# Layers' ends of a patch-FFT convolution kernel: the last half slabs multiply by an exchanged spectrum, and the last slab pair is added to x together

## The chip, the cores and the metric

The kernel runs on the 8 cores of one Trainium2 chip. Each core computes one image of the batch of 8, and no core talks to another. The metric is the time on the device in microseconds (us) of the slowest of the eight cores.

## The reference

x is (8, 48, 64, 64). Four blocks follow one another, each on a group-normalised x (16 groups of 3 channels), each added to x:

```python
x = x + L0(_gn(x))      # channel attention
x = x + L1(_gn(x)); x = x + L2(_gn(x))
x = x + L3(_gn(x))      # recurrent scans over rows, then over columns
# L1 and L2:
hidden = conv1x1(x, w_hidden) + b_hidden                  # 48 -> 288
q, k, v = split(depthwise3x3(hidden, w_dw) + b_dw, 3)     # 96 channels each
q_fft, k_fft = rfft2(q in 8x8 patches), rfft2(k in 8x8 patches)
out = irfft2(q_fft * k_fft)                               # circular convolution in each patch
normed = (out - mean_c) / sqrt(var_c + eps) * gamma + beta  # over the 96 channels of a pixel
return conv1x1(v * normed, w_out) + b_out                 # 96 -> 48
```

## The kernel before

An image stays in SBUF as `x_rows`: partitions 0 to 63 hold the upper 32 rows, 64 to 127 the lower 32 (48 channels and 16 repeated ones in each half). It is worked in 8 **slabs** of 8 rows (512 pixels, 4 **blocks** of 128 pixels); even slabs lie in the upper partitions, odd ones in the lower, and slabs 2e and 2e+1 form **pair** e, one `x_pair(e)` of 128 partitions x 512.

Every engine has its instruction list written out by hand, for l = 0, 1 (the reference's L1 and L2), in a loop `for o in range(SLABS)` and a tail behind it; semaphores are all that orders the engines among one another. In the loop each slab is handled at several stages by several engines at a time: convolution of slab o, spectra and products of slab o-1, projection of slabs further back. The last slab (7) is cut in two **half slabs** of two blocks, called pieces i = 7 (`FIRST_HALF`) and i = 8 (`SECOND_HALF`); so there are 9 pieces in a layer (`PIECES`).

A piece goes through these steps, in order:

- PE: convolution passes (L897, L905) into `ps_qkv`; ACT `save_qkv` (L1250, L1251) to `qk_now` and `v_ring`.
- PE `spectrum` (L915): one fp32 matmul with `whole_dft` for q, one for k. A real FFT of a patch is kept as 64 real numbers, 32 "real" ones on one half of the partitions and 32 "imaginary" ones on the other. Each fp32 matmul is two records (passes) in the trace.
- ACT `save_xs`: q's spectrum to SBUF in three copies (L1258 to L1260): the imaginary half once, the real half twice.
- DVE `multiply`: four operations (L1644, L1645, L1648, L1650): two cross products of 64 partitions into `other`, one product of 128 into `joined`, and `joined += other`.
- PE `inverse` (L923): one matmul of `inverse_dft` with `joined`.
- DVE `stats`, `moments` (L1655, L1661), ACT `root`, DVE `scale_shift`: mean and 1/std of each pixel; ACT `normalise` (L1270) to `z`; POOL `gain` (L658, L660) multiplies by gamma and v. For the last half slab DVE does it all itself: `centre_last` (L1678) and `gain_last` (L1686 to L1694).
- PE `turn` (L933, transposes), ACT `save_yt` (L1278), PE `project` (L941 for slabs 0 to 5, with a `split_yt` (L1699) on DVE before; L944 for slab 6 and the two half slabs).
- DVE `residual` (L1705): projection plus bias plus x, back into `x_rows`, for one slab of 64 partitions at a time. When a pair is whole, `new_stats` (L1631) takes its channel statistics.

Behind the tail a layer closes with `channels` (L1400), the aggregate of all pairs' statistics, from which the next layer's norm and weights are made: nothing of the next layer's first convolution can start before it. Behind layer l = 1 it is the norm ahead of the scans, which are a chain of small steps and fill the rest of the span.

`res_done` counts residuals, `out_done` projections, `prod_done` and `joined_done` operations of `multiply`, `f_done` spectra, `inv_done` inverses. `LOADS` is a list of weight loads that POOL issues during the attention block (L616); ACT waits for all of them at one place (before L1216, L1217) and PE before the first `weight_norm`.

## Time and profile before

| | us |
|---|---|
| median of 3 runs | 395.58 (395.06 to 398.26) |
| the profiled execution's own time | 394.95 |
| its span on the slowest core (2) | 393.1 |
| span of core 5, the second slowest | 393.0 |
| spans of the eight cores | 389.4 to 393.1 |
| PE, DVE, ACT, POOL busy on core 2 | 362.7, 283.2, 185.1, 181.7 |

The time is that of the slowest core, and the span runs from its first to its last instruction. Times in the rows below count from the start of the span of the core that they belong to. PEclk is the share of TensorE's full clock (2.4 GHz) that was granted in a stretch; 0.5 is 1.2 GHz.

### The profile page before, as it was taken

How to read it: one execution, taken by the hardware profiler on the slowest of the kernel's cores; microseconds unless marked ns; L12 is line 12 of the kernel's file. 1: busy time of each engine (PE TensorE's matmuls, PEld its weight loads, DVE VectorE, ACT ScalarE, POOL GpSimd, SP SyncE). 2: the span in 40 equal slices, each digit the busy share in tenths (PEclk: the TensorE clock that was granted, in tenths of full speed). 3: DMA queues.
4: the chain of work that ended last, by engine and by line, in shares of the span. 5: the costliest groups of instructions: out<-in, count | busy, mean ns of one | idle time of the engine just before them, and what ended most of it. 6: DMA issues, size and time to landing. Idle time of an engine off the chain costs nothing.

```text
span 393.1 us, 13515 instructions; the slowest of 8 cores (389.4 to 393.1 us)
## 1 busy us (share of the span) xinstructions
PE 362.7 (92%) x5087; PEld 324.0 (82%) x5087; DVE 283.2 (72%) x1274; ACT 185.1 (47%) x522; POOL 181.7 (46%) x414
## 2 busy tenths in 40 slices
PE   3589999897999998997999996999999999999996
PEld 3579995786888874896888882899999989999995
DVE  5865736867877887737776768577777787777775
ACT  3767457744666665454655565582134461111110
POOL 7235740404333364213433365255555545556774
PEclk9999999998999995599999999689999999999999
DMA  5767544452232310144232100000000000000101
GB/s 144 205 156 166 125 93 149 95 110 59 59 57 59 58 17 2 41 92 82 59 57 60 16 0 3 4 3 4 4 5 4 3 4 5 3 4 9 31 24 33
DMA packets 15188, 20.69 MB, mean 53 GB/s; under 512 B 8441, under 2 KB 9497, under 8 KB 15090
## 3 DMA queue, kind: packets, MB, share of 16 engines
q1 hardware_dynamic: 13200, 14.69, 17.3%
q0 software_dynamic: 1552, 4.77, 5.3%
q8 instruction: 40, 0.66, 0.7%
q10 hardware_dynamic: 370, 0.35, 0.4%
q14 instruction: 26, 0.21, 0.2%
HBM read 6.94 MB, written 0.79 MB: 20 GB/s over the span
## 4 chain that ended last, share of the span: by engine, by line
PE 35%; POOL 19%; DVE 17%; issue 17%; DMA 6%; ACT 4%; SPq 1%; POOLq 1%; DVEq 0%; ACTq 0%
POOL below L725 18%; PE bank L897 8%; PE bank L820 7%; PE bank L915 4%; PE bank L923 3%; DVE joined L1650 3%; DMA taps<-xh 2%; PE bank L905 2%; DMA x_rows<-in_x 2%; DVE other L1645 2%; PE bank L933 2%; PE bank L941 2%; PE bank L780 2%; DVE joined L1648 2%; DMA taps_c<-taps 1%
## 5 line engine op out<-in xcount | busy, mean ns | idle before, releaser
L988 PE MATMUL bank<-fronts,w_part 112*128 112x32 bf16 x2274 | 117.0, 181 | 1.7 <-DVE fronts L1823 0.7
L725 POOL TENSOR_TENSOR below<-fronts 112x64 f32<-112x64 f32 (+1 forms) x256 | 74.9, 293 | 63.1 <-DVE fronts L1823 56.2
L988 PEld LDWEIGHTS bank<-fronts,w_part 112*128 112x128 bf16 x2274 | 91.5, 97 | 4.7 <-DVE fronts L1823 1.4
L897 PE MATMUL bank<-w_conv,taps 128*128 128x288 f32 x504 | 81.9, 308 | 0.0
L1010 PE MATMUL bank<-fronts,w_part 112*128 112x64 bf16 (+1 forms) x1155 | 80.1, 196 | 0.0
L1823 DVE TENSOR_TENSOR fronts<-bank,below 112x32 f32<-112x32 f32 x508 | 76.7, 188 | 2.1 <-PE bank L988 0.6
L897 PEld LDWEIGHTS bank<-w_conv,taps 128*128 128x128 f32 x504 | 71.2, 190 | 4.4 <-ACT v_ring L1251 0.4
L1010 PEld LDWEIGHTS bank<-fronts,w_part 112*128 112x128 bf16 x1155 | 57.9, 98 | 0.0
L652 POOL TENSOR_TENSOR z<-z,gains 128x384 f32<-128x384 f32 x12 | 12.4, 1034 | 76.2 <-ACT z L1270 76.2
L1250 ACT COPY qk_now<-bank 128x192 f32<-128x192 f32 x64 | 21.1, 331 | 28.9 <-PE bank L905 25.9
L1044 PE MATMUL bank<-fronts,one_part 112*128 112x128 bf16 (+3 forms) x196 | 33.4, 227 | 0.3 <-DVE fronts L1823 0.3
L820 PE MATMUL bank<-w_att,taps 128*128 128x288 f32 x196 | 27.6, 297 | 0.0
L820 PEld LDWEIGHTS bank<-w_att,taps 128*128 128x128 f32 x196 | 26.1, 188 | 0.0
L915 PE MATMUL bank<-qk_now,whole_dft 128*128 128x384 f32 (+1 forms) x72 | 23.8, 452 | 0.1
L1360 ACT COPY cols_in<-bank 48x64 f32<-48x64 f32 (+1 forms) x68 | 15.8, 233 | 17.1 <-PE bank L1044 15.8
L905 PE MATMUL bank<-w_conv,taps_c 128*128 128x288 f32 x112 | 23.4, 296 | 0.4 <-DMA taps_c<-taps 0.4
L1270 ACT ACTIVATE z<-bank,ln_shift,ln_rstd 128x96 f32<-128x96 f32 x60 | 21.3, 443 | 0.9 <-DVE ln_shift L1669 0.9
L923 PE MATMUL bank<-joined,eye_and_inverse 128*128 128x384 f32 (+1 forms) x36 | 15.6, 518 | 6.2 <-DVE joined L1650 5.7
L1705 DVE SCALAR_TENSOR_TENSOR x_rows<-bank,b_out,x_rows 64x512 f32<-64x512 f32 (+1 forms) x18 | 12.3, 685 | 11.4 <-PE bank L941 8.7
L1655 DVE BATCH_NORM_STATS2 bank<-bank 128x6 f32<-128x96 f32 x64 | 12.4, 259 | 9.3 <-PE bank L923 9.3
L1815 DVE TENSOR_TENSOR fronts<-bank,rows_in 112x32 f32<-112x32 f32 x63 | 12.1, 192 | 9.5 <-PE bank L988 2.9
L905 PEld LDWEIGHTS bank<-w_conv,taps_c 128*128 128x128 f32 x112 | 17.7, 188 | 0.6 <-DMA taps_c<-taps 0.6
(233 smaller groups left out, 642.6 us busy)
## 6 DMA issues: line engine op xcount, KB each, us to landing
taps<-xm SPq DMA_DIRECT2D x20, 160.0 KB, 2.4
taps<-xh SPq DMA_DIRECT2D x35, 80.0 KB, 2.2
taps<-xm SPq DMA_DIRECT2D x21, 63.0 KB, 2.2
taps_c<-taps SPq DMA_DIRECT2D x14, 80.0 KB, 2.5
taps_c<-taps SPq DMA_DIRECT2D x14, 72.0 KB, 2.6
raw<-in_raw_small SPq DMA_DIRECT2D x1, 720.0 KB, 7.0
raw<-in_taps SPq DMA_DIRECT2D x1, 720.0 KB, 9.0
raw<-in_raw_small POOLq DMA_DIRECT2D x1, 720.0 KB, 4.5
```

What stands on the lines that cost most here:

```text
L725: pool.tensor_tensor(below[0:SPAN, s % BELOWS, at:, :], fronts[0:SPAN, s % FRONTS, at:2, 1:1 + U], upper(s, at, 2 - at)[:, :, 1:1 + U], AL ...
L820: mm = pe.matmul(ps_att[b % QKV_BANKS][:, 0:6 * C], att_pixels(p, o % SLOTS, k), flat(w_att[:, p]), start=(p == 0), stop=(p == ATT_PASSES ...
L897: pe.matmul(ps_qkv[b % 2][:, 0:3 * CQ], pass_pixels(p, slot_of(l + 1, o), b), w_conv[:, p, :], start=(p == 0), stop=False)
L905: mm = pe.matmul(ps_qkv[b % 2][:, 0:3 * CQ], pass_pixels(p, slot_of(l + 1, o), b), w_conv[:, p, :], start=False, stop=(p == PASSES - 1))
L915: pe.matmul(spectrum_out(i, n), whole_dft[:, :], qk_now[:, o % 2, blk, c0:c0 + CQ], start=True, stop=True).then_inc(f_done, 1)
L923: pe.matmul(inverse_out(i)[:, span(i, CQ)], inverse_dft, joined[:, span(i, CQ)], start=True, stop=True).then_inc(inv_done, 1)
L988: mm = pe.matmul(out, w_part[part][0:SPAN, 3 * way + du, :], front[:, :, du:du + U], start=first and du == 0, stop=last and du == 2, skip_ ...
L1010: pe.matmul(rest_out(m, part, len(piece)), w_part[order][0:SPAN, 3 * way_to(m - LAG * part) + du, :], front[:, :, du:du + U], start=order ...
L1044: mm = pe.matmul(sum_bank(run_, i)[:, (s - at) * U:(s - at + here) * U].rearrange("p (n u) -> p n u", u=U), one_part[0:SPAN, :], upper(s, ...
L1250: act.copy(qk_now[:, o % 2, k, :], ps[:, 0:2 * CQ])
L1270: act.activation(z[:, slab_of(i) % 2, k, :], inverse_out(i)[:, k * CQ:(k + 1) * CQ], ACT.Identity, bias=ln_shift[:, k:k + 1], scale=ln_rst ...
L1823: dve.tensor_tensor(fronts[0:SPAN, m % FRONTS, part, 1:1 + U], ps[0:SPAN, at:at + U], below[0:SPAN, (m - LAG) % BELOWS, part - 1, :], ALU. ...
```

## The change

It touches the two half slabs (pieces 7 and 8) and slab 6, in both layers:

- **Products.** For a half slab, `spectrum` has a third matmul: k once more, with a DFT matrix whose two halves are exchanged, into a bank of its own (`swapped_out`). `save_xs` is then one copy of q's spectrum (128 partitions), `multiply` two operations of 128 partitions (`joined` = q x k, `other` = q x exchanged k), and `inverse` two matmuls that accumulate: one matrix for `joined`, one for `other`, signs and the addition within the matrices. The constants are a new load, `half_dft` (128 x 3 x 128 fp32).
- **Order.** ACT: `save_xs` of piece 7 ahead of slab 6's `root`; the last `save_qkv` between the second and third of slab 6's four `normalise` operations; piece 7's `normalise` ahead of slab 6's `save_yt`. DVE: for slab 6 `scale_shift` ahead of `split_yt` of slab 5; `new_stats` of pair 2 behind `gain_last`. PE: `inverse` of piece 8 ahead of `turn` of slab 6.
- **The last pair.** Slab 6's projection is two matmuls of 256 columns into two banks, and each half slab's projection goes to the other 64 partitions of one of these banks. So `residual` of slab 6 (64 x 512) and of the two half slabs (64 x 256 each) become two `last_residual` of 128 x 256, each with statistics of its 256 columns behind it, and the last pair has two entries in `x_stats`, of which the aggregate takes one more.

```diff
+        def swapped_out(i):
+            return ps_f[3 - 2 * (i % 2)][:, 0:BLOCKS // 2 * CQ]
+        def last_out(n):
+            return (ps_out, ps_o)[n][:, SLAB // 2 * n:SLAB // 2 * (n + 1)]
...
+            (half_dft[:, :, :], d["half_dft"])]
...
             def spectrum(l, i):
...
+                if i >= FIRST_HALF:
+                    pe.wait_ge(prod_done, products_to(l, i))
+                    pe.matmul(swapped_out(i), half_dft[:, 0, :], qk_now[:, o % 2, blk, CQ:2 * CQ], start=True, stop=True).then_inc(swap_done, 1)
             def inverse(l, i):
...
-                pe.matmul(inverse_out(i)[:, span(i, CQ)], inverse_dft, joined[:, span(i, CQ)], start=True, stop=True).then_inc(inv_done, 1)
+                    pe.wait_ge(prod_done, products_to(l, i) + 1)
+                    pe.matmul(out, half_dft[:, 1, :], joined[:, at], start=True, stop=False)
+                    pe.wait_ge(prod_done, products_to(l, i) + 2)
+                    pe.matmul(out, half_dft[:, 2, :], other[:, at], start=False, stop=True).then_inc(inv_done, 1)
...
+                elif i == LATE:
+                    pe.wait_ge(yt_ready, i + l * PIECES + 1)
+                    for n in range(2):
+                        mm = pe.matmul(last_out(n)[0:HALF, :], w_outT[l][0:CQ, :], whole_turned(i)[:, SLAB // 2 * n:SLAB // 2 * (n + 1)], start=True, stop=True)
...
-                    mm = pe.matmul(turn_out(i)[0:HALF, span(i, 128)], w_outT[l][0:CQ, :], whole_turned(i), start=True, stop=True)
+                    mm = pe.matmul(last_out(i - FIRST_HALF)[HALF:128, :], w_outT[l][0:CQ, :], whole_turned(i), start=True, stop=True)
...
                 spectrum(l, SECOND_HALF)
+                inverse(l, SECOND_HALF)
                 turn(l, SLABS - 2)
-                inverse(l, SECOND_HALF)
...
             def save_xs(l, i):
...
+                if i >= FIRST_HALF:
+                    act.wait_ge(prod_done, products_to(l, FIRST_HALF))
+                    act.copy(q_real[:, span(i, CQ)], spectrum_out(i, 0)).then_inc(xs_ready, 1)
+                    return
...
+                    if o == SLABS - 1:
+                        save_xs(l, FIRST_HALF)
                     run(root, l, o - 1)
                     if o == SLABS - 1:
-                        save_xs(l, FIRST_HALF)
-                        normalise(l, SLABS - 2)
+                        normalise(l, SLABS - 2, slice(0, 2))
                     if o != 1:
                         run(save_qkv, l, o, 3)
 
+                normalise(l, SLABS - 2, slice(2, BLOCKS))
                 save_xs(l, SECOND_HALF)
                 root(l, FIRST_HALF)
+                normalise(l, FIRST_HALF)
                 save_yt(l, SLABS - 2)
-                normalise(l, FIRST_HALF)
                 root(l, SECOND_HALF)
...
-                    act.wait_ge(res_done, SLABS - 1)
+                    act.wait_ge(res_done, RESIDUALS)
...
+                if i >= FIRST_HALF:
+                    dve.wait_ge(xs_ready, m + 1)
+                    dve.wait_ge(f_done, 2 * m + 2)
+                    dve.wait_ge(inv_done, FIRST_HALF + l * PIECES)
+                    dve.tensor_tensor(joined[:, at], q_real[:, at], k_freq, ALU.mult).then_inc(prod_done, 1)
+                    dve.wait_ge(swap_done, i - FIRST_HALF + 2 * l + 1)
+                    dve.tensor_tensor(other[:, at], q_real[:, at], swapped_out(i), ALU.mult).then_inc(prod_done, 1)
+                    return
...
+            def last_residual(l, n):
+                dve.wait_ge(out_done, FIRST_HALF + n + l * PIECES + 1)
+                at = slice(SLAB // 2 * n, SLAB // 2 * (n + 1))
+                to = x_pair(PAIRS - 1)[:, at]
+                dve.scalar_tensor_tensor(out=to, in0=last_out(n), scalar=b_out[l], in1=to, op0=ALU.add, op1=ALU.add).then_inc(res_done, 1)
+                dve.wait_ge(res_done, LATE + n + l * RESIDUALS + 1)
+                dve.bn_stats(x_stats[:, PAIRS - 1 + n, :], to).then_inc(x_stat, 1)
...
                 gain_last(l)
-                residual(l, SLABS - 2)
-                residual(l, FIRST_HALF)
-                residual(l, SECOND_HALF)
-                new_stats(l, SLABS - 1)
+                new_stats(l, SLABS - 3)
+                last_residual(l, 0)
+                last_residual(l, 1)
```

## Rows read from the trace of the kernel before

**Rows 1.** Busy time by stretch, core 2: layers' ends, and what follows the first.

```profile
core 2: us, PE busy (x) PEld busy (x) DVE busy (x) ACT busy (x) POOL busy (x), PEclk, DMA share, GB/s
143.10:157.80 14.70, 12.89 (x56) 7.36 (x54) 12.03 (x42) 8.89 (x25) 5.69 (x11) 0.71 0.01 2
157.80:169.90 12.10, 11.81 (x74) 10.40 (x73) 8.50 (x16) 5.28 (x9) 3.76 (x8) 0.65 0.18 38
233.36:247.02 13.66, 10.67 (x56) 6.42 (x54) 11.66 (x41) 7.07 (x21) 6.92 (x10) 0.92 0.02 4
```

**Rows 2.** The same columns: core 4 at the first end; core 5 at both.

```profile
141.02:154.24 13.22, 9.72 (x56) 5.82 (x54) 11.83 (x42) 8.87 (x25) 5.70 (x11) 1.00 0.01 2
154.24:165.13 10.89, 10.03 (x72) 8.84 (x73) 8.40 (x16) 5.27 (x9) 2.84 (x6) 0.84 0.16 37
...
143.14:157.21 14.07, 11.07 (x56) 6.66 (x54) 11.82 (x41) 8.89 (x25) 5.69 (x11) 0.88 0.01 2
232.47:246.95 14.48, 12.75 (x56) 7.12 (x54) 11.66 (x42) 7.07 (x21) 6.90 (x10) 0.73 0.02 4
```

**Rows 3.** Timeline of core 4, first end, first half slab: start, duration (us), instructions.

```profile
143.83 0.40 PE L941 MATMUL bank<-yt_hi,w_out 96*64 96x512 f32 x1
...
144.74 0.59 PE L923 MATMUL bank<-joined,eye_and_inverse 128*128 128x192 f32 x2 [0.52 <-DVE joined L1650]
...
145.37 0.62 PEld L915 LDWEIGHTS bank<-qk_now,whole_dft 128*128 128x128 f32 x4 [0.33 <-ACT v_ring L1251]
145.37 0.92 PE L915 MATMUL bank<-qk_now,whole_dft 128*128 128x192 f32 x4
...
146.00 0.31 ACT L1258 COPY q_imaginary<-bank 64x192 f32<-64x192 f32 x1 [0.68 <-PE bank L915]
```

**Rows 4.** The same timeline, second half slab up to its last product.

```profile
147.23 0.35 DVE L1648 TENSOR_TENSOR joined<-q_real,bank 128x192 f32<-128x192 f32 x1
...
147.35 0.61 PE L933 MATMUL bank<-eye_and_inverse,z 128*96 128x128 f32 x4 [1.06 <-POOL z L660]
...
148.00 0.58 ACT L1278 COPY yt_whole<-bank 96x512 f32<-96x512 f32 x1 [0.71 <-PE bank L933]
...
148.03 0.59 PE L923 MATMUL bank<-joined,eye_and_inverse 128*128 128x192 f32 x2
...
148.48 0.75 ACT L1270 ACTIVATE z<-bank,ln_shift,ln_rstd 128x96 f32<-128x96 f32 x2
...
150.04 0.59 POOL L660 TENSOR_TENSOR z<-z,v_ring 128x192 f32<-128x192 f32 x1
150.16 0.81 DVE L1690 SCALAR_TENSOR_TENSOR z<-z,ln_rstd,gains 128x96 f32<-128x96 f32 x2
...
151.01 0.36 DVE L1694 TENSOR_TENSOR z<-z,v_ring 128x192 f32<-128x192 f32 x1
```

**Rows 5.** The same timeline, tail; and the page's group of channel statistics.

```profile
151.78 1.17 PE L944 MATMUL bank<-yt_whole,w_outT 96*64 96x256 f32 x4
...
152.46 1.01 DVE L1705 SCALAR_TENSOR_TENSOR x_rows<-bank,b_out,x_rows 64x256 f32<-64x256 f32 x2 [0.44 <-PE bank L944]
...
153.51 0.69 DVE L1631 BATCH_NORM_STATS2 x_stats<-x_rows 128x6 f32<-128x512 f32 x1
...
L1655 DVE BATCH_NORM_STATS2 bank<-bank 128x6 f32<-128x96 f32 x64 | 12.4, 259 | 9.3 <-PE bank L923 9.3
```

**Rows 6.** Timeline of core 2, first end, at half clock: the last projections.

```profile
154.55 1.97 PE L944 MATMUL bank<-yt_whole,w_outT 96*64 96x256 f32 x4
```

**Rows 7.** Core 2: last weight load's issue, the cast that awaits them, landing times.

```profile
47.66 0.55 POOL L616 DMA_DIRECT2D weight_groups<-in_weight_groups  x1
...
53.32 1.15 ACT L1217 CAST w_part<-w_scan 112x1152 bf16<-112x1152 f32 x1
...
raw<-in_taps POOLq DMA_DIRECT2D x1, 576.0 KB, 8.2
...
gains<-in_gains POOLq DMA_DIRECT2D x1, 192.0 KB, 3.1
```

More of the change, by code:

```diff
@@ L56 @@
 SUM = 4
[L57 removed]
+SELF, PAIRED, PRODUCTS, HALF_PRODUCTS = 4, 30, 3, 2
 PASSES, TAPS, ATT_PASSES = 11, 9, 7
@@ L910, in spectrum @@
                 pe.wait_ge(qkv_ready, BLOCKS * (o + l * SLABS) + blk.stop)
-                wait(pe, prod_done, PRODUCTS * (i + l * PIECES - 1))
+                wait(pe, prod_done, products_to(l, i - 1) if i else products_to(l, 0) - HALF_PRODUCTS * l)
                 if l == 0 and i == 0:
@@ L1759, in _ @@
                     run(moments, l, o - 1)
-                    run(split_yt, l, o - 2)
-                    run(scale_shift, l, o - 1)
+                    if o < SLABS - 1:
+                        run(split_yt, l, o - 2)
+                        run(scale_shift, l, o - 1)
+                    else:
+                        scale_shift(l, o - 1)
+                        split_yt(l, o - 2)
                     if o == SLABS - 1:
```

40 lines of the change are left out of this document (24 added, 16 removed).

## Prediction, made before the changed kernel was run

> **What bounds the kernel now.** I read the spans and clocks of all cores first, then the chain of waits of the slowest core around its two layers' ends, then the timeline of these ends on a core at full clock, because the change touches nothing else. No engine is the bound there: the work of the last slabs goes round PE, ACT, DVE and POOL in turn. From the first pixel statistics of slab 6 to the aggregate that releases the next layer, a core whose clock stays up takes 13.22 us, in which DVE is busy for 11.83 and PE for 9.72 [rows 2]; core 2 takes 14.70 at its first end, with a granted clock of 0.71, and 13.66 at its second, with 0.92 [rows 1]. So an end has two versions: at full clock a ring of short dependent steps, at half clock (1.2 GHz) a tail in which PE's fp32 matmuls are late. I work out both, on core 4's first end (full clock, times of that core) and then on core 2's tail.
>
> **First half slab (piece 7).** Removed: two of ACT's three copies, 0.31 each [rows 3], and two of DVE's four operations (the two that stay are like the product of 0.35 at 147.23 [rows 4]). Added on PE: a third spectrum matmul and a second inverse matmul. An inverse matmul is two passes in 0.59 and two spectrum matmuls are four in 0.92 [rows 3], so one matmul more costs 0.33. DVE's products end some 0.4 earlier, not 0.8, since `split_yt` now stands between `scale_shift` and them. But PE gains nothing: it has 0.33 more ahead of the projection of slab 5, whose last matmul started at 143.83, and the old inverse waited only 0.52 for the products (144.74) [rows 3]. 0.52 - 0.33 lets the new one start 0.19 earlier, and its second matmul makes the result 0.14 later; if PE runs it back to back with the projection, the result is 0.14 earlier. I take 0.
>
> **Second half slab's spectra.** They started at 145.37 after 0.33 of waiting for ACT's last copy to `v_ring` [rows 3]. That copy moves ahead of two of the four `normalise` operations, so the wait goes: 0.3 earlier. What is moved behind it, two operations of slab 6, ends 0.12 later because it now also follows both copies of `save_qkv`; POOL's slab 6 and its `turn` (147.35 [rows 4]) go 0.12 later with it.
>
> **Second half slab's products.** The first of three copies started at 146.00 [rows 3]; one copy now ends at 145.70 + 0.31 = 146.0, where DVE is still ending `moments`. The exchanged spectrum is the third matmul on PE and lands at about 146.17. Products: 146.00 to 146.35 and 146.39 to 146.74. The inverse's first matmul runs beside the second product, the second starts at 146.78 and needs 0.59: result at 147.37. Before, it started at 148.03 [rows 4], result 148.62, held by the products and by slab 6's `turn`, which it now precedes. **1.25 earlier.** PE has issued it by 147.2, before `turn` is ready at 147.47, so this wait in PE's queue holds up nobody; each 0.1 by which it came later than 147.4 would hold up slab 6's whole path by 0.1.
>
> **Piece 7 on ACT and POOL.** `normalise` (148.48, 0.75 [rows 4]) need no longer wait for slab 6's `save_yt`: 147.07 to 147.82. POOL's two operations then end at 149.21, not at 150.63 (150.04 + 0.59 [rows 4]): 1.42 earlier.
>
> **The last gain.** `save_yt` of slab 6 (148.00, 0.58 [rows 4]) is 0.12 later: 148.12 to 148.70. Behind it on ACT stands the `root` of the last half slab, ready long before; this is the new wait, and DVE's `gain_last` is who waits for it. Root 148.98, reciprocal 149.17, two gains, product: 150.14, against 151.37 (151.01 + 0.36 [rows 4]). **1.23 earlier.** The two gains took 0.81 with POOL's operation of 0.59 beside them [rows 4], where DVE's second, alone, took 0.31; now POOL is done at 149.21, just as they start, so I count 0.55. If they meet after all, 0.26 of the 1.23 is lost. The Trainium skill (GPSIMD Engine Reference, Specifications) says that GpSimd's SBUF interface is shared with VectorE where a VectorE instruction has two SBUF inputs; by that rule the overlap is full price here, since both inputs of these gains lie in SBUF, and the trace's first gain agrees.
>
> **Tail at full clock.** Slab 6's projection is as many columns as before. The four last passes of projection took 1.17 from 151.78 [rows 5]; with `turn` of the last half 1.23 earlier and piece 7's projection ahead of it, the second half slab's result comes at 151.80 instead of 152.95 (1.15). Before, what followed was a residual of 0.48 and statistics of 512 columns of 0.69 [rows 5]. Now DVE's own queue decides: first residual from 151.32, its statistics, second residual, its statistics. Statistics of 256 columns aren't in the trace; 96 cost 0.26 and 512 cost 0.69 [rows 5], so between these, on the straight line 0.43. 151.32 + 0.51 + 0.34 + 0.51 + 0.46 gives the aggregate at 153.14: **1.10 earlier than 154.24**. The bounds of the statistics (0.26 to 0.69) make it 1.4 to 0.6. Slab 6's residual (0.74) disappears, pair 2's statistics (0.69) take its place ahead of the first `last_residual`, covered because DVE waits there until 151.3 anyhow. ACT's halo copy needs both residuals now, where it needed slab 6's alone; behind it stand the 0.72 cast and a copy, done by 154.0, and ACT is next asked for the weights' root at about 154.9: free, with 0.9 of cover.
>
> **Tail at half clock.** There PE sets the end: slab 6's projection of 1.97 from 148.2 on, `turn` of both halves (0.21 a pass) behind it, then the last projections, 1.97 for four passes from 154.55 on core 2 [rows 6]. The last half's product no longer decides, and these projections come only 0.5 earlier. With the shorter statistics behind them (0.27) the end gains **0.78**.
>
> **Elsewhere.** The new constants are one DMA more on POOL's queue, 192 KB, behind the last load issued at 47.66 for 0.55; the like load of gains landed after 3.1 [rows 7]. 48.2 + 0.6 + 3.1 = 51.9 is ahead of ACT's cast at 53.32 [rows 7] by 1.4: nothing. POOL's squares are 0.55 later, and their readers come some 6 us behind. An aggregate of 30 numbers instead of 24: under 0.05.
>
> **Sum.** On core 2 the first end is at half clock for most of its tail (0.78), the second only in its last 2 us (1.05): 1.8, so its span becomes 391.3 and the profiled execution's 394.95 becomes 393.1. That execution is 0.63 below the median of the runs. **395.58 - 1.85 = 393.7.** With the bounds of the statistics, of the shared port and of piece 7's inverse (which reaches the end only where POOL's path decides), a layer brings 0.4 to 1.4: 392.8 to 394.8.
>
> **Rivals.**
> *The clock stays up (15%).* Behind the second spectra PE is idle for 1.06 until `turn` [rows 4], and on core 2 the clock fell to half from 1.0 there and stayed so over the next stretch, 12.10 us where core 4 took 10.89 [rows 1, 2]. The change fills this hole with a matmul and two inverses. If that keeps the clock, core 2 would gain 2.6 and 1.5 at its ends and 1.2 behind the first. Core 5 would then be the slowest: 14.07 and 14.48 [rows 2] become 12.12 each, 393.0 - 4.3 = 388.7, and the median 391.2. Against it: core 4's clock stayed up over the same hole, and idle times of 0.7 to 1 remain further on. The Trainium skill (TensorE: Matmul & The Clock Gate, What's actually happening) says that the gate follows how busy PE has recently been; by that rule a denser end speaks for this rival.
> *The ring gives less than it should (18%).* If the products, which never were late on PE for piece 7, are also not what is late for piece 8, or the moved steps give back what the shorter ones bring (the new order on ACT puts `root` behind a copy), the products do nothing for the time. Then only the last pair pays, 0.4 an end: 394.8. For it: half clock already takes 0.3 of the 1.1.
> *The new load is late, slower (5%).* It would have to land 4.5 us after its issue's end for ACT to stand at its cast, with `save_v` and the attention's folds queued behind it. From then on it costs one for one. At the 8.2 that a load of the same queue took [rows 7] it lands at 57.0, 3.7 late, and the time is 393.7 + 3.7 = 397.4. Against it: that load had 576 KB.
>
> **How the numbers follow.** The forecast has 58%, the rivals 15, 18 and 5, and 4% are left to anything else, slower or faster. The range leaves out half of the clock's rival and the slower one: 391.7 to 395.4. This kernel's measurement tells 1% (3.96 us) from no change. Faster by over 1% is under 391.6, nearly the whole of the clock's rival reaching that far: 10%. Slower by over 1% needs a load later than any of that size: 2%.
>
> **What the profile after should show.** Aggregate less first statistics of slab 6: 12.1 on a core at full clock, 13.9 at half clock. One ACT copy and two DVE products per half slab, the last inverse ahead of slab 6's `turn`; statistics of 256 columns at about 0.43; ACT's root for the last half slab directly behind `save_yt`; the stretch behind an end, and the scans, as before. I'm wrong if PE waits between the last inverse and `turn` of slab 6 with POOL long done, if `gain_last` starts later than 8.2 us into an end at full clock, or if the clock of the slowest core differs.

## The result, and the profile after

The changed kernel takes **390.15 us** (median of 4 runs, 389.81 to 390.98), the kernel before, on the same chip, 395.32 (4 runs, 393.35 to 398.26): ratio **0.987**, 95% interval 0.983 to 0.991. That is 5.2 us faster where I had forecast 1.85, and 1.6 us under the lower end of the range. The profiled execution took 389.82.

I compare by stages: first statistics of slab 6 to the aggregate (an end); aggregate to the first copy of the next layer, or to the first scan step; the rest. These are means over the eight cores of the profiled execution, in us.

```
                                   before    after
up to the first end's start        141.95   141.53
first end                           13.90    12.08
behind it, to the first copy        11.58    11.67
middle, to the second end's start   63.81    63.67
second end                          13.93    12.08
behind it, to the first scan step    4.34     3.67
scans                              141.64   141.63
the 16 ends                 13.21 - 14.70   12.07 - 12.10
ends with half clock in them           12        0
```

The gain lies in the two ends and in the weights' norm behind the second, and there in two kinds. An end that had full clock before went from 13.22 to 12.08: two ends bring **2.28**. And no end has half clock any more: 12 of 16 had it, and the mean end was 0.69 longer than one at full clock, so this brings **1.39** at the ends and **0.67** behind the second, where five cores had 4.76 and now all have 3.67. Sum 4.3 of the 4.8 by which the mean span of these two executions fell; most of the rest lies ahead of the first end, which nothing here touches. The windows of core 4 (stretch, its length, busy time and number of instructions of each engine, granted clock, DMA share, GB/s; both ends, and what follows each):

```profile
142.34:154.43 12.09, 10.39 (x66) 7.49 (x64) 10.02 (x38) 6.81 (x20) 5.70 (x11) 1.00 0.01 2
154.43:166.30 11.87, 11.22 (x72) 9.93 (x73) 8.53 (x16) 6.12 (x11) 3.73 (x8) 0.71 0.19 39
230.00:242.10 12.10, 10.39 (x66) 7.50 (x64) 10.04 (x38) 5.83 (x17) 6.91 (x10) 1.00 0.01 2
242.10:245.80 3.70, 2.60 (x35) 2.18 (x35) 2.13 (x11) 1.37 (x3) 0.38 (x1) 1.00 0.02 7
```

and of core 5, the core that the rival *the clock stays up* made the slowest (both ends, and behind the second):

```profile
141.78:153.87 12.09, 10.38 (x66) 7.49 (x64) 10.04 (x38) 6.82 (x20) 5.69 (x11) 1.00 0.01 2
229.00:241.08 12.08, 10.37 (x66) 7.48 (x64) 10.03 (x38) 5.84 (x17) 6.90 (x10) 1.00 0.01 2
241.08:244.74 3.66, 2.60 (x35) 2.18 (x35) 2.09 (x11) 1.32 (x3) 0.37 (x1) 1.00 0.02 6
```

The reader is to see the column with 1.00 four times at the ends, where [rows 1] has 0.71 and 0.92 and core 5 in [rows 2] 0.88 and 0.73. Half clock is still in the stretch behind the first end, in six of eight cores (0.71 on core 4). It costs 1 us there, but what such a core loses the middle gives back: its length is 63.1 to 63.9 in those six cores and 64.2 to 64.4 in the two without (*Both holes filled* below has what sets the two stages together).

The cores also lie closer together. Means and ratios leave out executions in which the chip was in a slower state, longer by some per cent whatever the kernel; over the others the mean span fell from 390.72 to 386.56, by 4.16, and the slowest core's excess over the mean from 2.46 to 1.69, which would be another 0.77 of the time. This second part is uncertain: three other sets of executions of the kernel before had an excess of 2.0 to 2.1, and the changed kernel without its last pair's part has 2.1. In the profiled execution of before, the two slowest cores, 2 and 5, were the ones with the longest ends (28.36 and 28.55 for both ends together).

The first end of core 4 after, from the inverse of piece 7 to the aggregate; what answers to [rows 3 to 5]. Its end begins at 142.34, where [rows 3] counts from 141.02, so 1.32 is to be taken off for a comparison:

```profile
146.04 0.49 PE L947 MATMUL bank<-other,half_dft 128*128 128x192 f32 x2
...
146.37 0.81 PE L931 MATMUL bank<-qk_now,whole_dft 128*128 128x192 f32 x4
...
146.89 0.32 ACT L1286 COPY q_real<-bank 128x192 f32<-128x192 f32 x1 [0.57 <-PE bank L931]
...
147.33 0.35 DVE L1679 TENSOR_TENSOR joined<-q_real,bank 128x192 f32<-128x192 f32 x1
...
147.56 1.00 POOL L676 TENSOR_TENSOR z<-z,v_ring 128x384 f32<-128x384 f32 x1
147.60 0.35 DVE L1681 TENSOR_TENSOR other<-q_real,bank 128x192 f32<-128x192 f32 x1
...
148.06 0.52 DVE L1711 SCALAR_TENSOR_TENSOR ln_shift<-ln_mv,ln_rstd 128x2 f32<-128x2 f32 x1
...
148.23 0.49 PE L947 MATMUL bank<-other,half_dft 128*128 128x192 f32 x2
148.61 0.75 ACT L1302 ACTIVATE z<-bank,ln_shift,ln_rstd 128x96 f32<-128x96 f32 x2 [0.99 <-DVE ln_shift L1711]
...
148.71 0.61 PE L957 MATMUL bank<-eye_and_inverse,z 128*96 128x128 f32 x4
...
149.84 0.30 ACT L1296 ACTIVATE ln_std<-ln_mv,eps 128x2 f32<-128x2 f32 x1
...
150.18 0.59 POOL L676 TENSOR_TENSOR z<-z,v_ring 128x192 f32<-128x192 f32 x1
150.37 0.74 DVE L1732 SCALAR_TENSOR_TENSOR z<-z,ln_rstd,gains 128x96 f32<-128x96 f32 x2
...
151.15 0.36 DVE L1736 TENSOR_TENSOR z<-z,v_ring 128x192 f32<-128x192 f32 x1
...
152.60 0.48 DVE L1755 SCALAR_TENSOR_TENSOR x_rows<-bank,b_out,x_rows 128x256 f32<-128x256 f32 x1 [0.49 <-PE bank L972]
...
153.12 0.43 DVE L1757 BATCH_NORM_STATS2 x_stats<-x_rows 128x6 f32<-128x256 f32 x1
153.46 0.47 DVE L1755 SCALAR_TENSOR_TENSOR x_rows<-bank,b_out,x_rows 128x256 f32<-128x256 f32 x1
...
153.96 0.43 DVE L1757 BATCH_NORM_STATS2 x_stats<-x_rows 128x6 f32<-128x256 f32 x1
...
154.43 0.29 DVE L1434 BATCH_NORM_AGGREGATE chan_mv<-x_stats 128x2 f32<-128x30 f32 x1
```

### The profile page after: what moved, and what is told of

Read it like the earlier page. It is cut to its first block, busy times and chain, and to the rows that moved or that the text cites. A ratio compares the mean times of both kernels' runs of the same rounds, so it can differ in the third digit from the quotient of the medians.

```text
span 387.7 us, 13538 instructions; the slowest of 8 cores (384.0 to 387.8 us)
## 1 busy us (share of the span) xinstructions
PE 355.5 (92%) x5107; PEld 320.4 (83%) x5107; DVE 279.0 (72%) x1266; ACT 182.8 (47%) x514; POOL 183.3 (47%) x415
## 4 chain that ended last, share of the span: by engine, by line
PE 45%; DVE 17%; issue 11%; POOL 11%; DMA 7%; SPq 5%; ACT 4%; POOLq 1%; DVEq 0%; ACTq 0%
PE bank L1016 10%; POOL below L741 10%; PE bank L913 9%; PE bank L1038 5%; PE bank L931 4%; DMA taps<-xh 3%; PE bank L836 3%; PE bank L941 3%; DVE joined L1692 2%; SPq L508 2%; PE bank L921 2%; PE bank L965 2%; DMA x_rows<-in_x 2%; PE bank L1072 2%; DVE joined L1690 1%
## 5 line engine op out<-in xcount | busy, mean ns | idle before, releaser
L1038 PE MATMUL bank<-fronts,w_part 112*128 112x64 bf16 (+1 forms) x1155 | 81.1, 198 | 0.0
L913 PE MATMUL bank<-w_conv,taps 128*128 128x288 f32 x504 | 80.9, 306 | 0.0
L1876 DVE TENSOR_TENSOR fronts<-bank,below 112x32 f32<-112x32 f32 x508 | 75.8, 188 | 2.1 <-PE bank L1016 0.6
L913 PEld LDWEIGHTS bank<-w_conv,taps 128*128 128x128 f32 x504 | 70.3, 188 | 4.4 <-ACT v_ring L1279 0.4
L1405 ACT COPY cols_h<-bank 112x128 f32<-112x128 f32 (+1 forms) x16 | 4.2, 265 | 29.0 <-PE bank L1072 29.0
L941 PE MATMUL bank<-joined,eye_and_inverse 128*128 128x384 f32 x28 | 12.2, 519 | 5.7 <-DVE joined L1692 5.2
```

Source lines behind the costliest of these rows:

```text
L913: pe.matmul(ps_qkv[b % 2][:, 0:3 * CQ], pass_pixels(p, slot_of(l + 1, o), b), w_conv[:, p, :], start=(p == 0), stop=False)
L941: pe.matmul(out, inverse_dft, joined[:, at], start=True, stop=True).then_inc(inv_done, 1)
L1038: pe.matmul(rest_out(m, part, len(piece)), w_part[order][0:SPAN, 3 * way_to(m - LAG * part) + du, :], front[:, :, du:du + U], start=order ...
L1876: dve.tensor_tensor(fronts[0:SPAN, m % FRONTS, part, 1:1 + U], ps[0:SPAN, at:at + U], below[0:SPAN, (m - LAG) % BELOWS, part - 1, :], ALU. ...
```

## Experiments

Fourteen more kernels. A **hole** is a time in an end in which PE stands idle. Each ratio is against executions of the kernel before that ran beside that kernel (median 394.4 to 394.9), so it is not the quotient of two times of the table. Beside the time I give three numbers from each profile: what an end takes at full clock, how many of the 16 ends have half clock in them, and **T**, the mean over the eight cores from the first end's start to the last instruction, which leaves out the 140 us ahead of the first end; these differ from one profile to the next by up to 1.8 us. T is 249.20 before and 244.80 after. The last three columns come from one execution per kernel.

```
                                  us      ratio (95%)             end   half    T
before                          395.32    1                      13.22   12  249.20
after                           390.15    0.987 (0.983-0.991)    12.08    0  244.80
before, first hole filled       394.72    0.999 (0.996-1.003)    13.22    4  247.65
before, both holes filled       391.31    0.992 (0.989-0.995)    13.23    0  246.17
before + last pair              394.59    0.999 (0.996-1.002)    13.28   14  248.87
before + order                  399.86    1.013 (1.010-1.016)    14.09   15  254.51
after without order             393.36    0.998 (0.995-1.001)    12.80   11  247.34
  the same, a hole filled       391.5     0.991 (0.987-0.994)    12.82    0  246.19
after without last pair         389.88    0.990 (0.987-0.994)    12.09    0  244.67
after, turn ahead of inverse    393.1     0.995 (0.992-0.998)    12.94    0  246.50
after, save_yt ahead            393.05    one run                13.22   11  248.47
  the same, a hole filled       392.68    one run                13.22    0  247.12
after, more filler              389.18    0.988 (0.984-0.991)    12.08    0  243.55
  the same, without last pair   389.6     0.987 (0.985-0.990)    12.09    0  243.76
after, late last copy, timed    389.17    0.988 (0.985-0.990)    11.87    0  244.34
  the same, more filler         389.2     0.986 (0.985-0.988)    11.87    0  243.17
```

### Is it the hole? The clock alone

**First hole filled**, the kernel before with small matmuls where PE waits for POOL behind the second spectra (the 1.06 at 147.35 in [rows 4]). `keep_busy(n)` issues n matmuls of a constant bf16 tile of 128 x 128 whose result nobody reads, some 0.06 us each; the kernel before has such filler already in other waits:

```diff
                 spectrum(l, SECOND_HALF)
+                keep_busy(14)
                 turn(l, SLABS - 2)
```

> The kernel before with 14 small bf16 matmuls (0.055 us each) behind the second half slab's spectra, so that PE does not stand idle for 1.06 us there; nothing else changed. Theory H (this hole is where the clock is lost): no core is at half clock in an end, all ends take 13.2 us instead of 13.2 to 14.7, the time falls by some 1.5 to 3 us. Theory D (the whole end is too thin, or it is chance from run to run): at least a third of the 16 ends still has a fall, as 13 of 16 have before, and the time stays within 1 us.

The falls went from 12 (not 13, as the expectations have it) to 4, between what the two theories had said, but the time hardly moved: 394.72. Core 0, first and second end:

```profile
141.29:155.53 14.24, 11.97 (x70) 7.48 (x68) 11.81 (x42) 8.88 (x25) 5.69 (x11) 0.88 0.01 2
...
230.92:244.14 13.22, 10.50 (x70) 6.66 (x68) 11.66 (x41) 7.05 (x21) 6.92 (x10) 1.00 0.01 3
```

Where the clock falls answers why some are left. Before, 7 of the 12 falls begin 6.1 to 6.7 us into an end, where that hole closes (6.3) or just behind, and 5 begin at 10.2 to 11.4, 0.5 to 1.7 us behind a second one: 0.98 us at 8.7, between slab 6's projection and the turn of piece 7. Core 4 before, first end (it begins at 141.02):

```profile
150.69 0.42 PE L933 MATMUL bank<-eye_and_inverse,z 128*96 128x128 f32 x2 [0.98 <-POOL z L660]
```

With the first hole filled none begins at 6, and all four at 10.4 to 10.6. In this execution two cores lost some 4 us ahead of their first end, at 146 instead of 142, so its time says less than T, 1.55 down. Over all executions the mean span fell by 0.75 only (390.72 to 389.97), and the slowest core's excess over it rose from 2.46 to 3.18; why it rose is not shown.

**Both holes filled**: the same 14 matmuls in the second too.

```diff
                 project(l, SLABS - 2)
+                for _ in range(14):
+                    pe.matmul(ps_f[1][:, 0:128], one_part[:, :], one_part[:, :], start=True, stop=True)
                 turn(l, FIRST_HALF)
```

> The kernel before, with nothing of the change, and 14 small matmuls on TensorE in each of the two long holes of a layer's end (behind the second spectra, 1.06 us; between slab 6's projection and piece 7's turn, 0.98 us). Theory A, the clock falls by how much of the end TensorE idles in all: idle time in an end goes from 3.37 to about 1.7 us, all 16 ends stay at full clock and take 13.2 us, the stretch behind the first end gets no shorter; mean span of the eight cores 1.4 to 2 us under that of the kernel before (about 389), which is then the clock's part of the change alone. Theory B, it hangs on something else that the change does (its products or its order): 4 to 12 of 16 ends still show half clock, mean span within 0.8 us of before.

```profile
141.12:154.34 13.22, 11.38 (x84) 7.43 (x82) 11.82 (x41) 8.87 (x25) 5.70 (x11) 1.00 0.01 2
154.34:165.24 10.90, 9.03 (x72) 7.59 (x73) 8.40 (x16) 5.27 (x9) 2.85 (x6) 1.00 0.17 39
228.57:241.79 13.22, 11.38 (x84) 7.43 (x82) 11.67 (x42) 7.05 (x21) 6.90 (x10) 1.00 0.01 1
```

This is core 2, the slowest of [rows 1]: its first end, what follows, and its second end. At the ends theory A came out: 16 ends of 13.2 at full clock, with not one step of the kernel's own work changed, and **3.1 us of time gained** (391.31 against 394.41 in the same comparison; T 3.03 down). I had expected 1.4 to 2 on the mean span, which fell by 3.0. The ends give 1.4 and the norm behind the second 0.4; this **1.8 is the clock's part**. Another 1.1 comes from the stretch behind the first end with the middle (74.25 instead of 75.4), where theory A had expected nothing.

Some 20 us behind the first aggregate PE waits for `joined`: 0.4 to 0.9 in six cores of the kernel before, 0.2 to 1.0 in all eight of the changed one, and not at all here. The traces lead from this wait to a transfer. `joined` is late because DVE's `taps` ahead of it waits for the second of two transfers `taps<-xh`, which is issued 12.2 to 12.5 us behind the aggregate in every kernel. Queue q8 brings the program's own instructions, in packets of 16 KB (0.02 MB). What was under way from that issue on (packets, MB, share of 16 DMA engines; KB and us from issue to landing), core 4 before, 166.45 to 169.5:

```profile
q8 instruction: 1, 0.02, 2.1%
taps<-xh SPq DMA_DIRECT2D x1, 80.0 KB, 4.5
```

With both holes filled no packet of q8 is in that window (core 2, 166.55 to 169.5, first line); it came earlier, between 161 and 163 (second line):

```profile
taps<-xh SPq DMA_DIRECT2D x1, 80.0 KB, 3.1
...
q8 instruction: 1, 0.02, 2.9%
```

This holds for all cores of all 17 profiles. In 13 of them the packet starts 13.8 to 15.0 us behind the aggregate, the transfer takes 3.8 to 5.0, and the two stages together 75.0 to 75.7 on average. In the four with the most filler (this kernel and the three with more filler behind the ends) it starts at 7.2 to 7.8, the transfer takes 3.1 to 3.3, and the two stages 74.2 to 74.3. So this 1.1 goes with a packet of code that no longer meets the transfer, and not with the clock; that the added instructions shifted it is argued from this pattern, as no run moved the packet alone. The transfer is what sets the two stages: in every core of every profile the second end starts 58.6 to 59.0 us behind its landing, whether or not the stretch behind the first end was at half clock. That is why the middle gives back what half clock costs there.

### What the parts do

**Last pair alone**, added to the kernel before, and **all but the last pair**, taken out of the changed one (in short):

```diff
-                residual(l, SLABS - 2)
-                residual(l, FIRST_HALF)
-                residual(l, SECOND_HALF)
-                new_stats(l, SLABS - 1)
+                last_residual(l, 0)
+                last_residual(l, 1)
```

> The kernel before with the last pair's part alone: two residuals of 128 x 256 with their own statistics, projections into two banks, products and order as before. My sum: 0.35 to 0.5 us an end, that is 12.8 at full clock. Theory H: the hole is still there, so the clock falls in about as many ends as before (13 of 16), and the time is 0.7 to 1 us lower. If this part were what keeps the clock, the ends would all be at full clock and the time 3 us lower.

> The changed kernel with slabs 6 and 7 added as before (three residuals of 64 partitions, one statistics of 512 columns); products, third matmul and order stay. My sum: an end of 12.1 + 0.4 = 12.5 us at full clock. Theory H: the hole is filled by the products' matmuls, all 16 ends stay at full clock, and the time lies 0.7 to 1 us above the changed kernel's. Theory D: some ends fall to half clock again.

Both sums missed: I had expected 12.8 with it alone and 12.5 without it. Alone it gave nothing at full clock: 13.28 against 13.22. The ends at half clock through most of their tail (granted clock 0.71) fell from 14.70 to 14.44. Without it the ends are as short as with it, and the time is the same (389.88 and 390.15, T 244.67 and 244.80). Tail of core 0 without it:

```profile
150.42 1.63 DVE L1739 SCALAR_TENSOR_TENSOR x_rows<-bank,b_out,x_rows 64x512 f32<-64x512 f32 x3
...
152.09 0.69 DVE L1657 BATCH_NORM_STATS2 x_stats<-x_rows 128x6 f32<-128x512 f32 x1
...
152.82 0.26 DVE L1426 BATCH_NORM_AGGREGATE chan_mv<-x_stats 128x2 f32<-128x24 f32 x1
```

Three residuals and one set of statistics, 1.63 and 0.69; with the part, two residuals and two sets in a row, from 152.60 to the aggregate at 154.43. Without the part, DVE does slab 6's large residual while PE is still at its last projections. The last residual starts 10.85 into the end, directly behind the one before it and 0.1 behind PE's last projection (10.75), and 1.2 of DVE's work follows. With the part, DVE idles for 0.49 until piece 7's projection is there and starts at 10.26; the first residual, its statistics, the second and its statistics then run without a break to the aggregate at 12.09, although PE was done at 10.74. The part took work that had been done beside PE and put it behind that wait.

**Order alone** and **all but the order**:

> The kernel before with the new order of operations on ACT, DVE and PE alone, no exchanged spectrum, last pair as before. The inverse of the second half slab stands ahead of slab 6's turn, but its products take four operations, so the inverse is ready only after the turn could start: PE waits. My sum: the end takes 12.9 to 13.3 at full clock (0.3 from the earlier spectra, 0.2 to 0.3 lost by the turn behind the inverse). Theory H: the hole stays (1 us and more), ends fall to half clock as before. If order alone keeps the clock, all ends are at full clock.

> The changed kernel with the order of operations of before on ACT, DVE and PE; exchanged spectrum, two products and last pair stay. The second spectra wait for ACT's last copy again and the turn of slab 6 stands ahead of the last inverse. Theory S (products and order pay only together: by themselves they leave the old queues late): the end takes 12.8 to 13.3 us at full clock, not 12.1, and since PE is idle again for some 0.7 us ahead of the turn, a part of the 16 ends falls to half clock; time 392 to 394.5. Rival (the shorter products pay by themselves): 12.3 and all ends at full clock, time 390.5.

Alone, the order makes the kernel slower: 399.86, 5.2 us above the kernel before beside it (394.65). I had expected 12.9 to 13.3 at full clock; the one end that kept its clock took 14.09, and the 15 others 15.3 to 17.8. Core 4, both ends (the first kept its clock), and what PE did at the first:

```profile
141.30:155.39 14.09, 9.42 (x56) 5.88 (x54) 11.83 (x42) 8.91 (x25) 5.82 (x11) 1.00 0.01 2
...
230.58:246.34 15.76, 11.68 (x56) 7.06 (x54) 11.92 (x42) 7.08 (x21) 7.01 (x10) 0.82 0.02 3
```

```profile
147.19 0.99 POOL L660 TENSOR_TENSOR z<-z,v_ring 128x384 f32<-128x384 f32 x1
...
148.92 0.36 DVE L1652 TENSOR_TENSOR joined<-joined,other 128x192 f32<-128x192 f32 x1
...
149.33 0.59 PE L923 MATMUL bank<-joined,eye_and_inverse 128*128 128x192 f32 x2 [1.78 <-DVE joined L1652]
...
149.76 0.60 PE L933 MATMUL bank<-eye_and_inverse,z 128*96 128x128 f32 x4
```

With three copies and four operations the products are ready at 149.28. PE's queue holds `turn` of slab 6 behind the last inverse, though POOL was done at 148.18, and PE stands for 1.78: the new wait that the prediction named ("each 0.1 by which it came later than 147.4 would hold up slab 6's whole path by 0.1"), which the short products avoid. Six of its 15 falls begin at 7.3 to 7.9 us, within this wait. The products without the order give 0.42 an end (12.80), and 11 ends fall, as theory S had it; the time (ratio 0.995 to 1.001) is not told from that of the kernel before. The same with the second hole filled:

> The changed kernel with the order of before (the run in which 11 of 16 ends fell to half clock, full-clock ends 12.80), plus 14 small matmuls between slab 6's projection and piece 7's turn (hole of 0.97 us). Theory A, TensorE's idle time decides: no end falls, all 16 take 12.8 us, mean span about 387.9 to 388.3 (1.2 under the same kernel unfilled, 389.19), time about 392. Theory B, the order itself decides: about 11 of 16 ends still fall, mean span about 389.2, time 393.4.

No end fell, all took 12.82, and the time is 391.5, where it was 393.36 unfilled. So the hole, and not the order as such, let its clock fall.

**Turn ahead of inverse**, one step of PE's order undone:

```diff
                 spectrum(l, SECOND_HALF)
-                inverse(l, SECOND_HALF)
                 turn(l, SLABS - 2)
+                inverse(l, SECOND_HALF)
```

> The changed kernel with one pair of lines exchanged: on PE the turn of slab 6 stands ahead of the second half slab's inverse, as before. The inverse's result comes at the turn's end, some 0.7 us later than the 6.3 of the changed kernel, counted from the start of an end, so the last gain starts later by 0.3 to 0.7: ends of 12.3 to 12.8 us. PE stands idle from the end of the third spectrum matmul to the turn, about 1.2 us. Theory H (the hole is where the clock is lost): falls to half clock come back in at least 4 of 16 ends. Theory D (it is the rest of the end): all ends stay at full clock.

Ends of 12.94, 0.86 longer (0.1 above my range), and no fall in 16. This speaks against theory H as I had stated it, since the old hole is open again and larger. Core 4, PE alone:

```profile
148.14 0.61 PE L957 MATMUL bank<-eye_and_inverse,z 128*96 128x128 f32 x4 [1.20 <-POOL z L676]
...
151.85 0.42 PE L957 MATMUL bank<-eye_and_inverse,z 128*96 128x128 f32 x2 [1.00 <-DVE z L1736]
```

Holes of 1.20 and 1.00, and the clock stayed up. In the version without the order they are 0.71 and 0.97, and 11 ends fell. So neither the size of one hole nor the idle time of the whole end decides (2.76 against 2.56 us). Between its two holes PE here works for 2.71 us without a break (slab 6's turn, the inverse, slab 6's projection, piece 7's turn), where the version without the order has 2.36 (the same without piece 7's turn), and the second hole stands 0.9 later in the end. Which of that matters no run tells.

**save_yt ahead** of piece 7's `normalise` on ACT, as before:

```diff
                 root(l, FIRST_HALF)
-                normalise(l, FIRST_HALF)
                 save_yt(l, SLABS - 2)
+                normalise(l, FIRST_HALF)
                 root(l, SECOND_HALF)
```

> The changed kernel with one step of its order undone: ScalarE turns slab 6's projected halves out (0.58 us) ahead of piece 7's normalise instead of behind it. If ScalarE's queue is what the last half slab waits in, its root, gains and everything behind come about 0.6 later: ends 12.6 to 12.8 us. If VectorE's own queue is, ends stay at 12.1.

> The kernel in which ScalarE turns slab 6's projected halves out ahead of piece 7's normalise (full-clock ends 13.22, 11 of 16 ends with half clock), plus 14 small matmuls on TensorE between slab 6's projection and piece 7's turn, in the hole of 1.10 us. If the holes make the falls, all 16 ends take 13.2 us at full clock and the mean span is about 0.8 us under 389.85. If the delay itself does, 8 or more ends still show half clock.

This one step is worth the whole 1.14 at full clock, more than the 0.5 to 0.7 that I gave it, and undone by itself it costs more than the whole order undone (12.80). Core 1 (its end begins at 140.94):

```profile
148.44 0.75 ACT L1302 ACTIVATE z<-bank,ln_shift,ln_rstd 128x96 f32<-128x96 f32 x2
...
149.09 0.29 ACT L1296 ACTIVATE ln_std<-ln_mv,eps 128x2 f32<-128x2 f32 x1
...
150.00 0.71 POOL L676 TENSOR_TENSOR z<-z,v_ring 128x192 f32<-128x192 f32 x1
150.30 0.63 DVE L1736 TENSOR_TENSOR z<-z,v_ring 128x192 f32<-128x192 f32 x1
```

The root comes 8.15 into the end instead of 7.50 (0.65 later, by `normalise`), and POOL's last operation, now later too, meets DVE's last product, which takes 0.63 instead of 0.36. That is 0.9 of the 1.14; the rest I did not trace. With a hole of 1.10 open again 11 ends fell; with 14 small matmuls in it none did, and the end stayed at 13.22.

**Late last copy**: slab 6's four `normalise` operations together again, ahead of the last `save_qkv`.

```diff
-                        normalise(l, SLABS - 2, slice(0, 2))
+                        normalise(l, SLABS - 2)
                     if o != 1:
                         run(save_qkv, l, o, 3)
-                normalise(l, SLABS - 2, slice(2, BLOCKS))
```

> The changed kernel with another step of its order undone: the last copy of the projections comes behind all four normalise operations of slab 6. If the second spectra stand on the path that sets the end, ends take 12.3 to 12.7 us, by one to two of ScalarE's operations of 0.3; if not, 12.1.

Here I was wrong by sign: ends of **11.87**, 0.21 shorter (a single execution, 388.65 us, T 244.59). Core 2 (its end begins at 141.47):

```profile
144.92 0.27 ACT L1279 COPY v_ring<-bank 128x96 f32<-128x96 f32 x1
145.00 1.00 POOL L674 TENSOR_TENSOR z<-z,v_ring 128x384 f32<-128x384 f32 x1 [2.35 <-ACT z L1302]
...
145.48 0.81 PE L931 MATMUL bank<-qk_now,whole_dft 128*128 128x192 f32 x4
...
146.09 1.00 POOL L676 TENSOR_TENSOR z<-z,v_ring 128x384 f32<-128x384 f32 x1
...
147.17 0.16 DVE L1710 SCALAR_TENSOR_TENSOR ln_shift<-ln_mv,ln_rstd 128x2 f32<-128x2 f32 x1
...
149.31 0.55 DVE L1731 SCALAR_TENSOR_TENSOR z<-z,ln_rstd,gains 128x96 f32<-128x96 f32 x2
```

The last copy ends at 145.19, and the spectra still start at 145.48, 4.01 into the end as in the changed kernel (4.03), because PE is busy with the inverse until then. POOL starts on slab 6 0.6 earlier and is done at 147.09, just ahead of `ln_shift`: 0.16 here. In the changed kernel POOL runs from 147.56 to 148.56, and `ln_shift`, which asks at 148.06, ends at 148.58. The last gains, too, take 0.55 instead of 0.74. Timed, and with more filler:

> The changed kernel with slab 6's normalise operations all ahead of the last copy, now timed (its one look gave ends of 11.87 to 11.89 and 388.65 us). By the ends alone, 0.42 us under the changed kernel: mean span 386.1, time about 389.7. If its clock pattern of the one look (half clock behind the first end in 2 cores instead of 6) is its own and no chance, mean span 385.7 to 385.9, time about 388.8 to 389.3.

> The changed kernel with slab 6's normalise operations all ahead of the last copy (the form whose ends took 11.87) and with the longer filler of small matmuls behind the ends (26 and 10 instead of 12, 6 and 4; the form whose stretch behind the first end took 10.92 in all cores). If the two add, ends take 11.87, the stretch 10.9, mean span 385.8 to 385.9 (that of the longer filler, 386.23, less two times 0.21), time 388.2 to 388.9. If the clock only falls elsewhere instead, mean span stays at 386.2 and the time at 389.2.

Ends 11.87 again in all cores. Half clock behind the first end, in two cores of the single execution, is in five of the timed kernel, so that pattern was not its own; with more filler the two gains add in T, but the time is above the 388.2 to 388.9 that I had expected. 389.17 and 389.2 us are about 1 us under the changed kernel, but their intervals against the kernel before overlap with its own, so that a version beats the changed one is shown in the ends and in T (244.34 and 243.17 against 244.80), not in the time. Both beat the kernel before. The wait in the middle is there without the filler (0.4 to 0.9, in five cores) and gone with it, as is the packet of code beside the transfer.

### Half clock behind the first end

```diff
             def weight_norm(call):
-                keep_busy(12)
+                keep_busy(26)
...
-                keep_busy(6)
+                keep_busy(10)
```

and likewise ahead of the scans.

> The changed kernel with more small bf16 matmuls behind each end: 26 instead of 12 while PE waits for the aggregate, 10 instead of 6 and 4 while it waits for the group variance. In the changed kernel's profile the clock falls behind the first end in 6 of 8 cores (that stretch 11.9 instead of 10.9 us) and right behind the second in all 8. If idle PE between end and first convolution is what loses it, the first stretch is 10.9 in all cores and the start of the scans has no fall: 0.8 us lower on the mean, 389.2 in time. If the filler comes in the way of the aggregate's matmul, the ends' followers get longer by up to 0.3. Rival: the fall only moves to a later place and the time stays.

> The same filler on the changed kernel without the last pair's part (slabs 6 and 7 added in three residuals as before). Without filler that version had ends of 12.09 us, as long as the changed kernel's 12.08, and the same time within its scatter. Expected: the same time as with filler and the pair's part, within 0.5 us; so the pair's part would be worth nothing in both.

Core 4, first end and what follows:

```profile
142.94:155.01 12.07, 10.93 (x79) 8.22 (x78) 10.03 (x37) 6.80 (x20) 5.69 (x11) 1.00 0.01 2
155.01:165.94 10.93, 9.44 (x80) 7.83 (x78) 8.44 (x16) 6.12 (x10) 2.84 (x6) 1.00 0.17 39
```

The stretch takes 10.92 in all eight cores instead of 11.67 on average, the middle 63.26 instead of 63.67, and T falls by 1.25. But these two stages, 1.16 of it, are the ones whose sum goes with the packet of code, which starts 7.2 to 7.4 us behind the aggregate here; half clock in the stretch had been given back in the middle. So the gain in T is no evidence for the clock. Behind the second end the clock still falls in six of eight cores, where I had expected no fall, and the scans take 141.54 instead of 141.62. The execution's part ahead of the first end was 1.2 longer, and the mean span of all runs fell by 0.33 only. Time 389.18: not told from 390.15. Without the last pair's part it is 389.6, within the 0.5 that I had allowed.

## Why the prediction was wrong

**The step that failed** is in the sum: "On core 2 the first end is at half clock for most of its tail (0.78), the second only in its last 2 us (1.05)". I took TensorE's clock as it was. The rival *the clock stays up* came true at the ends, in all 16, and I had given it 15%. My own sign of being wrong, "if the clock of the slowest core differs", came with it. Core 2 gained 2.61 and 1.58 at its ends where the sum had 0.78 and 1.05, and 1.1 behind the second where it had nothing. No end of the changed kernel was at half clock, so the terms for the tail at half clock could not be measured. What would have told was in the trace of before and was not used. I argued that core 4's clock stayed up over the same hole, one end of sixteen; the other ends showed that 12 had fallen, 7 of them where that hole closes or just behind, and 5 behind the next. An event that follows one of two places in 12 of 16 cases is likely to hang on them, and the change closed the first hole and nearly closed the second (PE's idle times in an end are now 0.32, 0.67, 0.13 and 0.56; they were 0.52, 1.06, 0.98, 0.31 and 0.50). The Trainium skill (TensorE: Matmul & The Clock Gate, What's actually happening) says that the gate follows how busy PE has recently been: the two filled kernels agree, 12 falls to 4 to none with nothing else changed. How busy PE is in the whole end does not settle it alone: the turn ahead of the inverse left it idle for 2.76 us without a fall.

**The rival's price** was 391.2 and the time is 390.15. I counted core 5's ends but not what follows its second, which [rows 2] don't show: it took 4.76 there and now 3.66, 1.1 less. My 388.7 for that core would have been 387.6. It took 386.6, as its first end began 1.4 earlier (141.78 instead of 143.14), which the change does not reach; the slowest core, 4, took 387.8. The 1.2 behind core 2's first end, a part of this rival, did not come: that stretch is still at half clock and takes 12.00 instead of 12.10.

**Terms at full clock.**
- First half slab, taken at 0: its inverse ends 4.19 into the end instead of 4.31. PE is the bound there, as argued.
- Second half slab's spectra, 0.3 earlier: 4.03 instead of 4.35. The size is right, the reason is not. The moved copy gives nothing (the late one gives the same start); it is the two copies fewer on ACT. And the split of `normalise` has a price that I did not see. Against the kernel before, POOL starts on slab 6 only 0.03 later (4.15 into the end instead of 4.12, priced at 0.12), but with the four operations together it starts at 3.53, and the end is 0.21 shorter.
- Second half slab's products: result predicted 6.35 into the end, measured 6.38.
- Last gain: last product's end predicted at 9.12, measured 9.17. I had the gains at 0.55, with POOL out of the way; they took 0.74, with POOL's 0.59 at 150.18 across the first. The 0.26 that I named as the loss if they met was nearly lost (0.19), and `save_yt` and the root, 0.1 to 0.2 earlier than I had them, hid it. The Trainium skill (GPSIMD Engine Reference, Specifications) has GpSimd share its SBUF interfaces with a VectorE instruction of two SBUF inputs; `ln_shift`, 0.52 until POOL ends and 0.16 without it, agrees.
- Statistics of 256 columns: 0.43 on the straight line, measured 0.43. Aggregate predicted 12.12 into the end, measured 12.09.
- **The last pair**, from which I expected 0.4 an end even if the products brought nothing, gives nothing at full clock and 0.25 to 0.29 at half clock (ends of the same granted clock compared, 0.71 and 0.73). In the rival *the ring gives less* it was the only term left, and without it that rival would have said "same as before", which is what that version measured.
- The order was not priced as one part. Alone it costs 0.87 an end (the one at full clock), with the short products it gives 0.72 (12.80 to 12.08). The products alone give 0.42. Only both together give 1.14.

**Elsewhere.** The new load delayed nothing: on core 2 it landed at 51.96, where the sum had 51.9 and ACT's cast starts at 52.83, and the stages ahead of the first end are no longer than before. The scans took 141.63 against 141.64.

**What stays open**: what pattern of idle time PE's clock tolerates. With its long holes filled no version had a fall (three were tried), but the version with the largest holes (1.20 and 1.00) had none. The wait some 20 us behind the first aggregate is followed to a transfer that takes 1 us longer beside a packet of code, but what sets when that packet comes was not tried by itself.

## What to carry to other kernels

Before forecasting on a kernel whose granted clock varies, list for every core and every repetition of the stage where the clock fell and what hole stands just ahead; one end that kept its clock over a hole is no evidence against two places behind which twelve lost it. Price an order of steps together with the durations that make it work, since the same order cost 0.87 an end with long products and paid 0.72 with short ones. Shortening the work ahead of a wait pays only where that engine is what is waited for last: look at what the engine itself still does behind its last wait. And before a gain of added filler is put down to the clock, see whether the packets of code came at another time: filler lengthens the program.

## What the runs showed of the hardware

- Small matmuls whose result nobody reads, 28 an end in holes in which PE only waited, made this kernel 0.8% faster (interval 0.5 to 1.1) with its own work unchanged. Of 3.0 us, 1.8 are the clock's: at half clock the last four passes of projection take 1.97 instead of 1.17 [rows 5, 6], and the norm ahead of the scans 4.76 instead of 3.64. Another 1.1 goes with the next point.
- A transfer of 80 KB took 3.8 to 5.0 us where a packet of 16 KB of the program's own instructions (some 1 us long) fell beside it, in 104 stretches of 13 profiles, and 3.1 to 3.3 in the 32 stretches where the packet had come 7 us earlier.
- The clock fell with idle times of 0.71 and 0.97 us in an end (11 of 16), and did not with 1.20 and 1.00 in another arrangement (0 of 16).
- A VectorE operation on 128 x 2 elements whose own time is 0.16 us took 0.52 where it met a GpSimd operation of 1.00 us, and ended when that one did.
